# Power tables of a vision tower made in two halves, with second PSUM banks for the experts

**Trace summary.** One profiled execution on the slowest core, in us unless ns is written; L12 is line 12 of the kernel. 1 busy time (PEld: TensorE's weight loads), 2 busy tenths in 40 slices (PEclk: granted clock), 3 DMA queues, 4 the chain that ended last, 5 costly groups with the idle time before them and its releaser, 6 DMA issues.

```text
span 1160.2 us, 26590 instructions
## 1 busy us (share of the span) xinstructions
PE 1068.6 (92%) x7943; PEld 697.8 (60%) x7944; DVE 812.9 (70%) x2124; ACT 346.8 (30%) x659; POOL 381.5 (33%) x352
## 2 busy tenths in 40 slices
PE   3187899999999999999999998799999999999994
PEld 3055657766776677767776676355555555555552
DVE  7988998899889988898889655444444444444442
ACT  4422442344334443443334331111111111111110
POOL 1010132023212321232113211155555555655564
PEclk9588998999999999999999999899999999999998
DMA  8443445455553555455555985599999877787875
GB/s 288 132 149 102 123 119 173 129 149 161 177 166 110 166 176 159 122 157 182 155 139 148 287 285 189 135 181 200 178 201 165 135 127 132 133 131 129 134 120 75
DMA packets 305135, 183.32 MB, mean 158 GB/s; under 512 B 256098, under 2 KB 274914, under 8 KB 302900
## 3 DMA queue, kind: packets, MB, share of 16 engines
q1 hardware_dynamic: 288324, 136.38, 47.1%
q0 software_dynamic: 15504, 36.46, 15.7%
q10 hardware_dynamic: 1248, 9.72, 2.4%
HBM read 55.36 MB, written 79.47 MB: 116 GB/s over the span
## 4 chain that ended last, share of the span: by engine, by line
PE 75%; DVE 5%; DMA 4%; issue 2%; SPq 1%; ACT 1%; POOL 0%; POOLq 0%; DVEq 0%; ACTq 0%
PE bank L1001 28%; PE bank L1165 11%; PE bank L1175 11%; PE bank L1166 11%; PE bank L1080 7%; PE bank L1015 4%; DMA wexp<-x3w 1%; PE bank L1068 1%; PE bank L1084 1%; DMA x_slots<-x3w,sl 1%; DMA wexp<-w_halves 1%; DVE wexp L1381 1%; PE bank L1067 0%; PE bank L1066 0%; PE bank L1065 0%
## 5 line engine op out<-in xcount | busy, mean ns | idle before, releaser
L1001 PE MATMUL bank<-wexp 128*128 128x256 f16 (+2 forms) x3252 | 407.3, 286 | 10.4 <-issue 5.9
L1001 PEld LDWEIGHTS bank<-wexp 128*128 128x128 f16 x3252 | 310.5, 99 | 90.9 <-issue 16.0
L1165 PE MATMUL bank<-wexp,rows_in 128*128 x852 | 257.7, 315 | 10.8 <-issue 6.7
L1166 PE MATMUL bank<-wexp,rows_in 128*128 x852 | 257.3, 315 | 0.0
L1733 DVE SCALAR_TENSOR_TENSOR mixed<-bank,mixed 128x352 f32<-128x352 f32 x71 | 37.2, 524 | 163.4 <-ACT mixed L1338 160.7
L979 POOL DMA_INDIRECT out<-x2w,rows_in x70 | 111.8, 1597 | 119.4 <-DMA out<-x2w,rows_in 90.0
L933 POOL TENSOR_TENSOR inv<-var,power 128x4 f32<-128x4 f32 x17 | 29.2, 1715 | 362.1 <-DVE var L1563 362.1
L967 POOL TENSOR_TENSOR ex<-base,ld 128x8 f32<-128x8 f32 x71 | 120.7, 1700 | 76.1 <-DVE ld L1711 50.1
L1165 PEld LDWEIGHTS bank<-wexp,rows_in 128*128 128x128 f16 x852 | 83.6, 98 | 69.8 <-issue 28.8
L1338 ACT ACTIVATE mixed<-bank 128x352 f32<-128x352 f32 x71 | 32.9, 463 | 299.3 <-PE bank L1166 299.3
L1175 PE MATMUL bank<-wexp,gates 128*128 (+1 forms) x477 | 111.7, 379 | 3.5 <-DMA gates<-mixed 2.0
(11 more groups left out here) (289 smaller groups left out, 1271.9 us busy)
## 6 DMA issues: line engine op xcount, KB each, us to landing
w_halves<-rows_in SPq DMA_DIRECT2D x16, 704.0 KB, 4.7
wexp<-w_halves ACTq DMA_DIRECT2D x8, 1088.0 KB, 5.3
wexp<-w_halves SPq DMA_DIRECT2D x8, 1088.0 KB, 6.2
h_tok<-tokens SPq DMA_DIRECT2D x16, 512.0 KB, 2.7
mixed<-h_tok SPq DMA_DIRECT2D x32, 256.0 KB
out<-h SPq DMA_DIRECT2D x32, 256.0 KB
w_halves<-rows_in SPq DMA_DIRECT2D x16, 384.0 KB, 5.1
rows_in<-in_L_ffn_w_gate SPq DMA_DIRECT2D x16, 352.0 KB, 5.3
```

The lines of the kernel that those rows point to most:

```text
L1001: last = MM(dst, stat_of(step, a), mov_of(step, b), start=(s_ == 0 and a + b == 0), stop=(s_ == len(steps) - 1 and a == 1))
L1165: MM(GB[:, 0:H], xT[b][:, a, c, :], wexp[:, u, o:o + H], start=s_, stop=e_)
L1166: last = MM(UB[:, 0:H], xT[b][:, a, c, :], wexp[:, u, o + H:o + 2 * H], start=s_, stop=e_)
```

**Starting point.**

| what | value |
| --- | --- |
| time, median of 3 runs | 1160.75 us (1159.69 to 1163.04) |
| the profiled execution's own time | 1161.9 us |
| its span in the trace | 1160.2 us |
| TensorE (PE) busy | 1068.6 us, 92% of the span |
| VectorE (DVE) busy | 812.9 us, 70% |
| ScalarE (ACT) busy | 346.8 us, 30% |
| GpSimd (POOL) busy | 381.5 us, 33% |
| mean granted TensorE clock | 0.968 of full speed |

**Computes.**

```python
V = jnp.exp(dA_log[:, :, None] * l)              # powers dA**l, l = 0..511, the "power tables"
K = 2.0 * jnp.einsum('chn,hnl->chl', Ct, V).real # tokens h, (16, 256, 512)
h = concat([cls_tok, K], axis=1)
h = h + recurrence_block(layernorm(h))           # gates, scan over the tokens, W_out, W_skip
u = layernorm(h)
logits = u @ gate_w                              # 8 experts, the top 2 of each token, softmax weights
routed = sum over the 2 experts of  w * (silu(u @ w_gate[e]) * (u @ w_up[e])) @ w_down[e]
shared = silu(u @ sw_gate) * (u @ sw_up) @ sw_down
out = h + routed + shared
```

**Patch.** The prologue computes the tables for the first 64 of the 128 j only (`JH`). The other 64 are computed in six parts, one each in rounds 0 to 5, at the end of the round ahead of its `scan`. Six rounds are unrolled in place of four. `pe` is written straight into the layout of `pet`, and ScalarE's copy from one to the other is gone. In the expert stage GB, UB and DB become pairs of banks, and the waits for their emptying look one tile further back. The eight filling stores are shared out anew (four on SyncE's queue, two on ScalarE's, two on GpSimd's), ScalarE's last early load of expert weights is issued later in round 16, and TensorE gets eight products of nothing before it waits for the table of tiles.

```diff
     eng.sem_inc(sem, 1)
+
+
+class Powers:
+
+
+    def __init__(self, v, ch, tmp):
+        self.TT, self.STT = v.tensor_tensor, v.scalar_tensor_tensor
+        self.do, self.link, self.tmp = ch.do, ch.link, tmp
+
+    def square(self, dst, a, in_place=False):
+
+        c = a.shape[2]
+        m = self.tmp[:, 0, :, 0:c]
+        (self.link if in_place else self.do)(self.TT(m, a, a, ALU.mult))
+        self.link(self.STT(dst[:, 1], a[:, 0], 2.0, a[:, 1], ALU.mult, ALU.mult))
+        self.link(self.TT(dst[:, 0], m[:, 0], m[:, 1], ALU.subtract))
+
+    def times(self, dst, a, b):
+
+        n, c = a.shape[2], a.shape[3]
+        m = [self.tmp[:, i, :, 0:n * c].rearrange("p r (n j) -> p r n j", j=c) for i in range(2)]
+        for r in range(2):
+            w = b[:, r:r + 1].rearrange("p r (o j) -> p r o j", o=1).broadcast_to([P, 2, n, c])
+            (self.do if r == 0 else self.link)(self.TT(m[r], a, w, ALU.mult))
+        self.do(self.TT(dst[:, 0], m[0][:, 0], m[1][:, 1], ALU.subtract))
+        self.link(self.TT(dst[:, 1], m[0][:, 1], m[1][:, 0], ALU.add))
...
@@ -185,6 +212,7 @@
         pet = low.take([P, 2, J, NB], F32)
         pg = low.take([P, 2, NB, J], F32)
         ph = low.take([P, 2, NB, J], F32)
+        pev = pet.rearrange("p r j n -> p r n j")
         early = Region(low.ap[:, low.at:])
         et = low.take([P, 4, JC, NA], F32)
         pp = low.take([P, 2, JC, NB, B], F32)
@@ -203,15 +231,14 @@
         with ExitStack() as ph0:
             t0 = sb_in(ph0)
-            pe_ = t0("pe", [P, 2, NB, J], F32)
             xj = rows_x.take([P, B, 2 * N, 2], F32)
             bj = t0("bj", [P, 2 * N, 2], F32)
             aj = t0("aj", [P, 2, 2 * N], F32)
             dtj = t0("dtj", [P, 2], F32)
             pw_ = t0("pw_", [P, 24, 2 * N], F32)
             dj = t0("dj", [P, 2, 2 * N], F32)
-            mtmp = late.take([P, 2, 2, 4 * J], F32)
-            sq = late.take([P, 4, 2, J], F32)
+            mtmp = late.take([P, 2, 2, 4 * JH], F32)
+            sq = late.take([P, 2, JH], F32)
             identf = t0("identf", [P, P], F32)
             gam = t0("gam", [P, KD], F32)
             gams = t0("gams", [P, KD], F32)
@@ -379,10 +405,6 @@
                     if i == 0:
                         for g in range(6, 8):
                             coefficients(g)
-                    if i == EARLY + LATE - 1:
-                        act.wait_ge(p_pe, 1)
-                        for r in range(2):
-                            nc.scalar.activation(pet[:, r].rearrange("p j n -> p n j"), pe_[:, r], ACT.Copy)
             @block.tensor
             def _(pe):
@@ -433,7 +455,7 @@
                 ch.do(TS(jp[:], io2[:], float(P), None, ALU.mult))
                 ch.do(nc.vector.memset(one8[:], 1.0))
                 ch.do(nc.vector.memset(brow[:], 0.0))
-                for tab in (pe_, pg):
+                for tab in (pev, pg):
                     ch.do(nc.vector.memset(tab[:, 0, 0:1, :], 1.0))
                     ch.do(nc.vector.memset(tab[:, 1, 0:1, :], 0.0))
                 link(nc.vector.tensor_copy(pcol[:], pi[:]))
@@ -472,20 +494,9 @@
                 link(TT(w(12), w(12), w(16), ALU.mult))
                 TT(w(14), w(14), w(16), ALU.mult).then_inc(p_f, 1)
-                def csq(dst, a):
-
-                    ch.do(TT(mtmp[:, 0, :, 0:J], a, a, ALU.mult))
-                    link(STT(dst[:, 1], a[:, 0], 2.0, a[:, 1], ALU.mult, ALU.mult))
-                    link(TT(dst[:, 0], mtmp[:, 0, 0, 0:J], mtmp[:, 0, 1, 0:J], ALU.subtract))
-
-                def cmul(dst, a, b, n):
-
-                    m = lambda i: mtmp[:, i].rearrange("p r (n j) -> p r n j", j=J)[:, :, 0:n, :]
-                    for r in range(2):
-                        w = b[:, r:r + 1].rearrange("p r (o j) -> p r o j", o=1).broadcast_to([P, 2, n, J])
-                        (ch.do if r == 0 else link)(TT(m(r), a, w, ALU.mult))
-                    ch.do(TT(dst[:, 0], m(0)[:, 0], m(1)[:, 1], ALU.subtract))
-                    link(TT(dst[:, 1], m(0)[:, 1], m(1)[:, 0], ALU.add))
+                pw = Powers(nc.vector, ch, mtmp)
+                d = lambda tab, i: tab[:, :, i, 0:JH]
+                ds = lambda tab, i, n: tab[:, :, i:i + n, 0:JH]
                 def low_half(i):
@@ -498,30 +509,28 @@
                         last = STT(half(kind, 1), staged(i), SW, half(kind, 0), ALU.mult, ALU.subtract)
                     last.then_inc(st_lo, 1)
-                d = lambda tab, i: tab[:, :, i, :]
                 v.wait_ge(p_tp, 1)
-                link(nc.vector.tensor_copy(d(pe_, 1), psum[0][:, 0:2 * J].rearrange("p (r j) -> p r j", r=2)))
+                link(nc.vector.tensor_copy(pev[:, :, 1, :], psum[0][:, 0:2 * J].rearrange("p (r j) -> p r j", r=2)))
                 apart(v, p_dc)
-                csq(d(pe_, 2), d(pe_, 1))
-                csq(d(pe_, 4), d(pe_, 2))
-                csq(d(pg, 1), d(pe_, 4))
-                cmul(pe_[:, :, 3:4, :], pe_[:, :, 1:2, :], d(pe_, 2), 1)
-                cmul(pe_[:, :, 5:8, :], pe_[:, :, 1:4, :], d(pe_, 4), 3)
-                apart(v, p_pe)
-                csq(d(pg, 2), d(pg, 1))
-                csq(d(pg, 4), d(pg, 2))
-                csq(sq[:, 0], d(pg, 4))
-                cmul(pg[:, :, 3:4, :], pg[:, :, 1:2, :], d(pg, 2), 1)
-                cmul(pg[:, :, 5:8, :], pg[:, :, 1:4, :], d(pg, 4), 3)
-                csq(sq[:, 1], sq[:, 0])
-                csq(sq[:, 2], sq[:, 1])
+                pw.square(d(pev, 2), d(pev, 1))
+                pw.square(d(pev, 4), d(pev, 2))
+                pw.square(d(pg, 1), d(pev, 4))
+                pw.times(ds(pev, 3, 1), ds(pev, 1, 1), d(pev, 2))
+                pw.times(ds(pev, 5, 3), ds(pev, 1, 3), d(pev, 4))
+                pw.square(d(pg, 2), d(pg, 1))
+                pw.square(d(pg, 4), d(pg, 2))
+                pw.square(sq, d(pg, 4))
+                pw.times(ds(pg, 3, 1), ds(pg, 1, 1), d(pg, 2))
+                pw.times(ds(pg, 5, 3), ds(pg, 1, 3), d(pg, 4))
                 v.wait_ge(p_tp, 2)
-                link(nc.vector.tensor_copy(d(ph, 0), psum[7][:, 0:2 * J].rearrange("p (r j) -> p r j", r=2)))
+                link(nc.vector.tensor_copy(ph[:, :, 0, :], psum[7][:, 0:2 * J].rearrange("p (r j) -> p r j", r=2)))
                 low_half(0)
-                cmul(ph[:, :, 1:2, :], ph[:, :, 0:1, :], sq[:, 0], 1)
+                pw.times(ds(ph, 1, 1), ds(ph, 0, 1), sq)
+                pw.square(sq, sq, True)
                 low_half(1)
-                cmul(ph[:, :, 2:4, :], ph[:, :, 0:2, :], sq[:, 1], 2)
-                cmul(ph[:, :, 4:8, :], ph[:, :, 0:4, :], sq[:, 2], 4)
+                pw.times(ds(ph, 2, 2), ds(ph, 0, 2), sq)
+                pw.square(sq, sq, True)
+                pw.times(ds(ph, 4, 4), ds(ph, 0, 4), sq)
                 for i in range(2, EARLY):
                     low_half(i)
@@ -614,6 +623,8 @@
         counts = Region(matches.ap)
         ohq = matches.take([P, E, P], F16)
         cmp1 = counts.take([P, E, TILES], F32)
+        mtm = sb("mtm", [P, 2, 2, 2 * JH], F32)
+        sq2 = sb("sq2", [P, 2, JH], F32)
         pq = sb("pq", [P, 4, 2, E], F32)
         rb = sb("rb", [P, 2, E], F32)
         base = sb("base", [P, E], F32)
@@ -698,7 +709,7 @@
         tiles = lambda k: 1 if isinstance(k, int) and k == 0 else 2
         cols = lambda k: tiles(k) * P
-        LOOP0, TRIPS = 4, (NCH - 6) // 2
+        LOOP0, TRIPS = 6, (NCH - 8) // 2
         LAST = NCH + 1
         clampc = lambda k: k if not isinstance(k, int) else min(k, NCH)
@@ -722,7 +733,7 @@
         htok = lambda k: not isinstance(k, int) or 1 <= k <= NCH
         rows_of = lambda k: (0 if isinstance(k, int) and k == 0 else k * 2 - 1)
-        GB, UB, DB = psum[1], psum[2], psum[5]
+        GB, UB, DB = (psum[1], psum[4]), (psum[2], psum[7]), (psum[5], psum[6])
         c_lw = sem("c_lw")
         job = {kind: i for i, (kind, src, to) in enumerate(jobs)}
...
@@ -837,10 +849,11 @@
                         sp.wait_ge(c_ri, 1)
                         sp.wait_ge(c_pw, 64)
-                        for e in range(5):
-                            pad_rows(sp, e)
+                        for e in range(4):
+                            pad_rows(sp, e, c_z)
                         sp.wait_ge(c_wo, 32 * NCH)
-                        sp.wait_ge(c_z, 16 * E)
+                        sp.wait_ge(c_z, 16 * 6)
+                        sp.wait_ge(c_zp, 16 * (E - 6))
                         sp.wait_ge(c_sca, 64 * (NCH + 1))
                         sp.wait_ge(d_tb, 1)
                         for b in range(4):
@@ -946,6 +959,12 @@
                                     out=xs_d.bitcast(I32), out_offset=bass.IndirectOffsetOnAxis(ap=sl[:, i, c:c + 1], axis=0),
                                     in_=x3w[:, i, :].bitcast(I32), in_offset=None,
                                 ).then_inc(c_sca, 32 // tiles(n))
+                    if isinstance(k, int) and k == LAST:
+                        gp.wait_ge(c_ri, 1)
```

(75 more changed lines are left out.)

**Predicted.** VectorE was taken to bound the prologue, TensorE the rounds (VectorE close behind) and the expert stage. 1160.75 - 8.1 (prologue) + 6 (rounds) - 3 (transitions and warming) = 1155.5 us, range 1147 to 1163.

**Outcome.** Change in run time: -0.29%.

The changed kernel takes 1159.75 us (median of 15 runs, 1155.23 to 1162.02), the kernel before, in the runs beside them, 1163.04 us (15 runs, 1159.3 to 1165.93). The ratio is 0.9971, with a 95% interval of 0.9958 to 0.9983: faster by 0.29%, about 3.4 us. The forecast was a gain of 5.25 us. The profiled execution took 1160.0 us with a span of 1158.5 us.

The account below looks back on a forecast made before the run.

Parts of the forecast that it names:

- VectorE sets the pace of the prologue: Prologue: VectorE is the limit; TensorE waits 27.2 us for the first VectorE work of the main block.
- 8.1 us saved there: Prologue: halving the width takes off 7,808 elements at about 1.04 ns each, 8.1 us, all ahead of TensorE's first wait.
- Rounds 0 and 1 give back 4 us: Rounds 0 and 1: not full of TensorE work, so their 4.7 us of added VectorE work cost nearly whole, 4 us.
- Rounds 2 to 5 give back only 2 us of 13.5: Rounds 2 to 5: with 4 us of slack in 60, only 2 us of their 13.5 us added VectorE work count.
- The second banks are worth nothing: Expert stage: the second banks gain about nothing, as the steady stage has no gap.
- Transition and warming worth 3 us: Start of the expert stage, TensorE busy 62.79 of 70 us: transitions and warming products return some 3 us.
- The strongest way to the slower side: Rounds: added VectorE work opens TensorE gaps; two clock falls, 5 us each, no transition gain, 1169 us; slower 0.17.

**Why the gain came, but smaller and from another place.**

**The main cause.** Halving the power tables is a trade within VectorE, and it brought nothing. The prologue ends 5.5 us earlier, and the power products in rounds 1 to 5 hold TensorE up by 8.0 us. The 8.0 us are read from one block of TensorE's matmuls that every round passes once: without the power products of the rounds it starts 0.4 us earlier in round 1 and 8.4 us earlier in round 6. The tables alone measured 1.0008 of the kernel before (0.999 to 1.0025, so between 1.2 us faster and 2.9 slower); by the block of round 6 four profiles with halved tables lie between 0.3 us ahead of and 4.3 us behind the two with the old prologue. The whole change's 0.9971 (0.9958 to 0.9983) comes from the transition into the experts with its second banks, which alone measured 0.9957 (0.9943 to 0.9972), 5.0 us. With everything of the change but the power products of the rounds (the second half of the tables copied instead) the kernel took 0.9917 (0.9882 to 0.9952), some 6 us less than with them.

**VectorE sets the pace of the prologue: right.** TensorE's wait for it fell from 27.2 to 22.2 us and its end moved from 52.97 to 47.50 us.

**8.1 us saved there: mis-sized, 5.5 us.** The forecast took one slope, 1.04 ns an element, for all operations. It missed that the change also writes `pe` straight into the layout in which its elements lie 8 apart. The half table in that layout took 6.62 us, the same products on consecutive elements 4.81 us. With `pe` kept consecutive both took 4.81 us, 1.8 of the missing 2.6 us; TensorE's wait ended only 0.85 us earlier there, as VectorE waited 1.52 us for ScalarE on the way. Where the elements are consecutive the slope was near: 225 ns for 64 elements, 292 for 128. The Trainium skill, Advanced Engine Details and Errata, section SBUF Cachelines, says that accesses which each fall on another 16-byte line are slower; 8 elements of four bytes are 32 bytes, and the trace agrees: 0.52 us against 0.36 for 192 elements written with that stride.

**Rounds 0 and 1 give back 4 us: the sum right, its reason in part luck.** The forecast counted the power products of both rounds, 4.7 us, nearly whole. Those of round 0 (1.8 us of VectorE) cost nothing, those of round 1 cost all of their 3.9 us: the block of round 2 starts 3.8 us later for them.

**Rounds 2 to 5 give back only 2 us of 13.5: wrong, 4.2 us.** This is the step that failed in kind. VectorE busy 55.69 us of 60 was read as a stock of idle time into which more work can be put. VectorE's order of work in a round is fixed, though, and a delay in it reaches the end of the round's chain. With the power products the chain of waits runs through VectorE nearly whole from 192 to 318 us, where without them, and in the kernel before, it runs through TensorE alone. Rounds 4 and 5 take 39.3 and 40.3 us with them in place of 38.0 each without (38.0 and 38.3 before). Round 3 takes 38.0 us with them and without, but VectorE's own round grew by 1.2 us there, which cost it its lead. In later rounds 1.6 us a round more VectorE work (the token tables with strided reads) left the round at 38.0 and 38.3 us; the 2.9 to 3.9 us of power products in each of rounds 3 to 5 didn't fit. The profiled pair, before and changed, loses 9.3 us between its first block and that of round 6, 1.3 more than the power products explain; a second profile of the old rounds has its block of round 6 1.5 us later than the first, so the rest is no more than profiles differ.

**The second banks are worth nothing: right in the steady stage, wrong at its start.** From 900 to 1100 us TensorE is as full with single banks. The gap of 1.31 us ahead of the second tile, though, is there with single banks and gone with pairs.

**Transition and warming worth 3 us: too small, 5.0 us measured alone (3.3 to 6.6).** The eight products keep the clock: without them TensorE idles 1.88 us and the first tile's matmuls take 0.50 us a piece for 11 of them, with them 0.31. The later weight load cut the wait at the last router from 3.37 us to about 1.46 in every kernel that has it, but in four of six the same time stood ahead of that wait. From the router to the last tile's last gate product the four kernels with the whole new transition take 427.1 to 429.3 us, the two with the old one 429.9 and 430.3. Which part carries the 5.0 us isn't settled: the gains at the first two tiles (3.3 us together) belong to the products and the banks, but the stretch up to the last tile is no longer than the changed kernel's 428.8 us when either is left out (428.8 without the products, 427.4 with single banks), and the tail behind it takes 19.3, 19.5 and 22.1 us in three kernels whose code is alike there.

**The strongest way to the slower side** (new gaps with falls of the clock) came in part. There is a new wait of 2.4 us behind the power products of round 1, and TensorE's clock from 140 to 150 us is 0.83 in place of 1.00, though two of the four profiles with these products show no such fall and pay the same 3.8 us for round 1. The fall from 0.87 to 0.83 from 160 to 200 us isn't theirs: without the power products of the rounds it is 0.83 as well.

By the profiled pair the sum is -5.5 + 9.3 - 5.5 = -1.7 us, where the forecast had -8.1 + 6 - 3 (which makes -5.1, or 1155.65 us, not 1155.5). The timed runs say -3.4 us; profiles of the same rounds differ by up to 3 us. That the time came within 2 us of the forecast is luck: the prologue and the rounds were too hopeful by 2.6 and 2.0 us, the transition too low by 2.0.

**What to carry to other kernels.**

Moving work from a stage that one engine bounds into a stage where the same engine is 93% busy was paid back there more than in full (5.5 us saved, 8.0 paid), as the amount per round passed the little slack of the chain. Another engine, or more rounds with less in each, would be the next things to try; neither was tried here. Before counting a saving by an element slope, look at how the operands lie: a layout change that comes with the edit can eat a good part of it. And when an edit bundles two ideas, time them apart: here one was worth 5 us and the other nothing.

**What the runs showed of the hardware.**

- VectorE on fp32 with elements 32 bytes apart: 0.52 us in place of 0.36 for a 192-element product whose output alone is strided; two 384-element products with strided inputs 1.68 us in place of 1.03.
- One strided input of two is enough: 512-element products took 1.08 us in place of 0.68 when one operand's innermost step was 512 bytes.
- After an idle stretch of 1.88 us TensorE's matmuls of the first expert tile took 0.50 us a piece for 11 matmuls, from the third on, and then 0.31 us (granted clock 0.88 and 0.84 in 734 to 740 and 740 to 746 us); with eight filler products (1.9 us) in that stretch all took 0.31 to 0.32 us (clock 1.00 in both).
